# Stacked key and query rows moved on chip by one transfer per slot, rows of maxima by small transfers, two quads' low maxima in fp32

**Profile.** The page is one execution under the profiler, slowest core; times in us unless marked ns, Lnnn a source line. Parts: engine busy times, 40 slices in busy tenths (PEclk is TensorE's granted clock), DMA queues, the critical chain, the costliest instruction groups (busy, mean ns, idle before and its releaser), DMA issues.

```text
span 112.7 us, 3982 instructions; the slowest of 8 cores (110.3 to 112.7 us)
## 1 busy us (share of the span) xinstructions
PE 94.2 (84%) x1646; PEld 55.9 (50%) x1646; DVE 70.3 (62%) x148; ACT 62.7 (56%) x132; POOL 29.7 (26%) x70
## 2 busy tenths in 40 slices
PE   5999689999999558998898876677869999999460
PEld 2346255586766336675453444343334474677340
DVE  0584959968639459378899889898792116013431
ACT  4208893375664345556986585977774446364000
POOL 7903964977020200014100200112000007400211
PEclk9999999999999975599999999975555899999985
DMA  2789997084323884300000000000000000100000
GB/s 64 168 179 215 178 253 216 31 196 141 84 100 112 239 195 125 145 28 3 6 0 6 0 6 0 0 6 0 0 0 6 0 9 0 45 7 6 0 23 23
DMA packets 9259, 7.93 MB, mean 70 GB/s; under 512 B 1998, under 2 KB 8110, under 8 KB 9242
## 3 DMA queue, kind: packets, MB, share of 16 engines
q1 hardware_dynamic: 8954, 7.62, 26.4%
q10 hardware_dynamic: 288, 0.07, 0.3%
HBM read 5.06 MB, written 2.62 MB: 68 GB/s over the span
## 4 chain that ended last, share of the span: by engine, by line
PE 56%; ACT 12%; issue 8%; DMA 6%; DVE 5%; POOL 5%; SPq 4%; POOLq 1%; ACTq 0%; DVEq 0%
PE ps L803 15%; PE ps L771 12%; ACT pr L960 9%; PE ps L596 7%; DMA qs<-q_scr 6%; PE ps L704 6%; POOL xn L504 3%; DVE hm L1065 2%; PE ps L784 2%; PE ps L812 2%; PE ps L649 2%; PE ps L818 2%; PE ps L624 2%; SPq L445 1%; SPq L458 1%
## 5 line engine op out<-in xcount | busy, mean ns | idle before, releaser
L960 ACT ACTIVATE pr<-ps 128x512 f32<-128x512 f32 (+3 forms) x80 | 40.1, 552 | 19.5 <-PE ps L784 12.2
L1065 DVE TENSOR_REDUCE hm<-ps 128x2 f32<-128x1024 f32 (+3 forms) x32 | 31.6, 1022 | 6.6 <-PE ps L704 5.0
L771 PE MATMUL ps<-qs,kb 51*64 51x128 bf16 (+3 forms) x432 | 18.6, 268 | 6.6 <-ACT pr L960 6.6
L803 PE MATMUL ps<-pr,v 128*9 128x128 f32 (+3 forms) x432 | 19.3, 318 | 0.3 <-ACT pr L960 0.3
L771 PEld LDWEIGHTS ps<-qs,kb 51*64 51x64 bf16 x432 | 10.2, 115 | 18.0 <-ACT pr L960 9.1
L1065 DVE TENSOR_REDUCE negm<-ps 128x2 f32<-128x1024 f32 (+3 forms) x16 | 12.5, 822 | 5.8 <-PE ps L711 5.7
L704 PE MATMUL ps<-kb,qs 51*64 51x512 bf16 (+3 forms) x128 | 12.9, 407 | 1.8 <-issue 1.1
L803 PEld LDWEIGHTS ps<-pr,v 128*9 128x9 f32 x432 | 10.1, 91 | 6.8 <-issue 1.3
L704 PE MATMUL ps<-kprod,qm 64*64 64x512 f32 (+3 forms) x128 | 11.1, 439 | 0.5 <-issue 0.5
L567 POOL CAST mcut<-negm 128x8 bf16<-128x8 f32 (+1 forms) x8 | 1.5, 188 | 31.3 <-DVE negm L1070 23.5
L596 PE MATMUL ps<-warm 128*128 128x512 bf16 x24 | 8.1, 511 | 1.2 <-DVE warm L1031 1.2
(11 more groups left out here) (123 smaller groups left out, 128.0 us busy)
## 6 DMA issues: line engine op xcount, KB each, us to landing
k_scr<-kparts SPq DMA_DIRECT2D x2, 384.0 KB, 3.8
kb<-k_scr SPq DMA_DIRECT2D x2, 288.0 KB
rope<-in_rope SPq DMA_DIRECT2D x2, 256.0 KB, 6.2
rope<-in_rope SPq DMA_DIRECT2D x1, 512.0 KB, 6.9
q_scr<-qparts SPq DMA_DIRECT2D x4, 128.0 KB, 3.6
k_scr<-kparts SPq DMA_DIRECT2D x2, 256.0 KB, 3.3
kb<-k_scr SPq DMA_DIRECT2D x2, 192.0 KB
late<-in_late SPq DMA_DIRECT2D x1, 320.0 KB, 4.0
```

The costliest lines, as they stand in the source:

```text
L771: last[c] = pe.matmul(ps[QB * kh:QB * (kh + 1), banks[c], col:col + w], keys, qs[R * c:R * c + ROWS, half, 2 * g + e, at:at + w], start=(c ...
L803: mm = pe.matmul(ps[VQ * i:VQ * i + VC, PV_BANK, at:at + w], v[:, kt, c * PAIRS + 2 * g + e, :], pr[:, n % PR, c, col:col + w], start=(kt ...
L960: act.activation(pr[:, u % PR, c, 0:w], ps[:, S_BANK[S_AT["s", u, c] % S_RING], 0:w], ACT.Exp, scale=SCALE).then_inc(exp_done, 1)
L1065: ins = dve.tensor_reduce(to[:, :, x - xs[0]], ps[:, bank:bank + 2, col:col + n], AX_X, ALU.max, negate=True)
```

**Starting point.**

| | before |
|---|---|
| median of 3 runs | 115.42 us (115.37 to 117.0) |
| the profiled execution's own time | 114.6 us |
| its span, slowest core | 112.7 us |
| spans of the 8 cores | 110.3 to 112.7 us |
| TensorE busy | 94.2 us (84%) |
| VectorE busy | 70.3 us (62%) |
| ScalarE busy | 62.7 us (56%) |
| GpSimd busy | 29.7 us (26%) |
| moved by DMA | 7.93 MB in 9259 packets |

**Task.**

```python
def _L0_attn_ref(x, qkv_w, qkv_b, out_w, out_b):
    qkv = (x @ qkv_w + qkv_b).reshape(Bx, Tx, 3, H, HD).transpose(2, 0, 3, 1, 4)
    q, k, v = (qkv[0], qkv[1], qkv[2])
    ...
    q = _apply_rotary(q, rope)
    k = _apply_rotary(k, rope)
    scores = jnp.einsum('bhqd,bhkd->bhqk', q, k) * scale
    scores = jnp.where(causal_mask, -jnp.inf, scores)
    attn = jax.nn.softmax(scores, axis=-1)
    out = jnp.einsum('bhqk,bhkd->bhqd', attn, v)
    out = out.transpose(0, 2, 1, 3).reshape(Bx, Tx, Dm)
    return out @ out_w + out_b

def _L0_ffn_ref(x, w_freq_real, w_freq_imag, bias):
    w = jax.lax.complex(w_freq_real, w_freq_imag)
    x_freq = jnp.fft.fft(x, axis=-1)
    y_freq = jnp.einsum('bnd,do->bno', x_freq, w)
    return jnp.real(jnp.fft.ifft(y_freq, axis=-1)) + bias

x = x + _L0_attn_ref(_layernorm(x), ...)
x = x + _L0_ffn_ref(_layernorm(x), ...)
```

**Patch.** All stacks are now filled by transfers inside the chip's SBUF: for each half, each of the six slots of q and of k goes from its part's tile to every eighth partition of the stack, for all heads at once. The scratch tensors, the selecting products, their table and their copies are gone; the stacks are first zeroed by GpSimd and take all 64 rows of a side in a product in place of 51. The rows of maxima of batches 0 to 7 are turned together, copied once by one engine to a staging tile, and taken to the stack by two small transfers; only the last batch's rows are copied directly, to a tile of their own, and enter its scores by extra small products with ones. The fp32 maxima are kept for low quads 0 and 1 alone; low quads 2 and 3 take theirs from the stacks. The loads are ordered anew, late layernorm rows are shared between GpSimd and ScalarE, and the orders of all engines are new.

```diff
-DIRECT = (0, 1, 2, 3, 4, 5, 6, 7, 8,)
+DIRECT = (NB - 1,)
 SPLIT_BY_DVE_FROM = NB - 1
-F32_BATCHES = 4
-SEL_QUADS = 2
-
...
-WARM_UPS = (22, 2)
+WARM_UPS = (14, 3, 10)
 
 PE_TEXT = (
-    "x m0 m1 k0 k1 q0 q1 m2 m3 c0 c1 c2 m4 r0 v0 m5 m6 s0 c3 m7 m8 c4 s1 v1 s2 m9 m10 c5 r1 r2 m11 p0.0 s3 t0 r3 m12 s4 m13 s5 m14 f0 s6 m15 f1 m16 s7 m17 "
-    "f2 p1.0 s8 m18 s9 p2.0 s10 m19 f3 t1 r4 m20 s11 m21 s12 p3.0 s13 m22 m23 s14 m24 p4.0 s15 m25 s16 m26 p4.1 s17 m27 s18 m28 r5 m29 p4.2 s19 m30 s20 m31 "
-    "s21 m32 s22 m33 s23 m34 s24 r6 m35 s25 m36 s26 m37 s27 m38 s28 r7 m39 s29 t2 s30 s31 r8 t3 p5.0 s32 t4 a0 p5.1 s33 o0 s34 p5.2 s35 t5 p6.0 s36 p6.1 "
...
-            j = slice(2 * quads[0], 2 * quads[-1] + 2)
-            return (kb[R * c + PART0:R * c + ROWS, half, j].rearrange("r j t -> r (j t)"),
-                    k_scr[half].rearrange("s (c d j) t -> c s d (j t)", c=SIDES, d=HD)[c][:, :, j.start * HALF:j.stop * HALF])
-
-        def q_in_rows(half, quads, c):
-            j = slice(2 * quads[0], 2 * quads[-1] + 2)
-            return (qs[R * c + PART0:R * c + ROWS, half, j].rearrange("r j t -> r (j t)"),
-                    q_flat.rearrange("(h s c d j t) -> h c s d (j t)", h=2, s=SLOTS, c=SIDES, d=HD, j=PAIRS)[half][c][:, :, j.start * HQ:j.stop * HQ])
-
-        def stack_wait(engine, half, g):
-
-            if half == 0 and g < SEL_QUADS:
-                engine.wait_ge(selected[g], 3)
-            else:
-                engine.wait_ge(stack_in[half][next(n for n, f in enumerate(FETCHES[half]) if g in f)], 64)
-                engine.wait_ge(rows_set, 32)
+        def k_rows(half, n):
+            return kb[FIRST_SLOT + n:P:STEP, half].rearrange("r j t -> r (j t)"), kparts[:, half, K_PART[n]]
+
+        def q_rows(half, n):
+            return qs[FIRST_SLOT + n:P:STEP, half].rearrange("r j t -> r (j t)"), qparts[:, half, Q_PART[n]]
+
+        def stack_wait(engine, half):
+            engine.wait_ge(q_in[half], 16 * SLOTS)
+            for h in range(half + 1):
+                engine.wait_ge(k_in[h], 16 * SLOTS)
+            engine.wait_ge(rows_set, 16)
 
         def queries(b, x):
...
 
         def cut_maxima(b):
             n = len(BATCHES[b][2])
-            return mcut[:, b, 0:SIDES * PARTS * n].rearrange("p (c a x) -> p c a x", c=SIDES, a=PARTS)
-
-        def row_places(b, c):
-            g, half, xs = BATCHES[b]
-            at = queries(b, xs[0]).start
-            return qs[R * c:R * c + PARTS, half, 2 * g:2 * g + 2, at:at + len(xs) * QB]
+            return mcut[:, b, 0:SIDES * CUTS * n].rearrange("p (c a x) -> p c a x", c=SIDES, a=CUTS)
 
         def copy_rows(copy, b, c):
             n = len(BATCHES[b][2])
             turned = ps[:, S_BANK[S_AT["r", b] % S_RING], :].bitcast(BF16)
             if b not in DIRECT:
-                return copy(stage[0:SIDES * PARTS * n, b, :], turned[0:SIDES * PARTS * n, 0:P]).then_inc(staged[b], 1)
-            return copy(row_places(b, c).rearrange("a e (x q) -> a e x q", x=n),
+                return copy(stage[0:SIDES * CUTS * n, b, :], turned[0:SIDES * CUTS * n, 0:P]).then_inc(staged[b], 1)
+            return copy(mrow[R * c:R * c + PARTS, :, 0:n * QB].rearrange("a e (x q) -> a e x q", x=n),
                         turned[R * c:R * c + PARTS, 0:n * P].rearrange("a (x e q) -> a e x q", x=n, e=2)).then_inc(rows_in[b], 1)
-
-        def take_selected(engine, u):
-
-            g, which = divmod(u, 3)
-            engine.wait_ge(s_filled, S_AT["c", u] + 1)
-            if which > 0:
-                engine.wait_ge(selected[g], which)
-            bank = S_BANK[S_AT["c", u] % S_RING]
-            engine.wait_ge(tables_set, 1)
-            return g, which, ps[:, bank, :]
 
         def oraw_columns(b):
             g, half, xs = BATCHES[b]
...
             def load_rows(sp, b):
-                n = len(BATCHES[b][2])
+                g, half, xs = BATCHES[b]
+                at = queries(b, xs[0]).start
                 sp.wait_ge(staged[b], 1)
-                stack_wait(sp, BATCHES[b][1], BATCHES[b][0])
-                for c in range(SIDES):
-                    for e in range(2):
-                        sp.dma_start(row_places(b, c)[:, e, :], stage[PARTS * n * c:PARTS * n * (c + 1), b, e * QB:(e + 1) * QB]).then_inc(rows_in[b], 16)
+                for e in range(2):
+                    sp.dma_start(qs[0:P:2 * STEP, half, 2 * g + e, at:at + len(xs) * QB],
+                                 stage[0:SIDES * CUTS * len(xs), b, e * QB:(e + 1) * QB]).then_inc(rows_in[b], 16)
 
...
             sp.dma_start(xk[:, 2:4, :], x_v[:, 2:4]).then_inc(x_in[1], 16)
+            sp.dma_start(wqk[:, 0:2, :].rearrange("p j d -> p (j d)"), first_in[:, D:3 * D]).then_inc(wq_in, 16)
+            sp.dma_start(rope[:, 0, 0:HALF], rope_in[:, 0, 0:HALF]).then_inc(rope_early, 16)
+            sp.dma_start(wqk[:, 2:4, :].rearrange("p j d -> p (j d)"), first_in[:, 3 * D:5 * D]).then_inc(wk_in, 16)
+            sp.dma_start(rope[:, 1, 0:HALF], rope_in[:, 1, 0:HALF]).then_inc(rope_early, 16)
             sp.dma_start(xk[:, 4:8, :], x_v[:, 4:8]).then_inc(x_in[2], 16)
-            sp.dma_start(wqk[:, 0:2, :].rearrange("p j d -> p (j d)"), first_in[:, D:3 * D]).then_inc(wq_in, 16)
-            for j in range(2):
-                sp.dma_start(rope[:, j, 0:HALF], rope_in[:, j, 0:HALF]).then_inc(rope_early, 16)
-            sp.dma_start(wqk[:, 2:4, :].rearrange("p j d -> p (j d)"), first_in[:, 3 * D:5 * D]).then_inc(wk_in, 16)
             for c in range(SIDES):
                 sp.dma_start(mask_k[R * c:R * (c + 1), :], mask_k_in[:, 0:P]).then_inc(masks_done, 16)
                 sp.dma_start(mask_q[R * c:R * (c + 1), :], mask_q_in[:, 0:QB]).then_inc(masks_done, 16)
             sp.dma_start(rope[:, :, HALF:], rope_in[:, :, HALF:]).then_inc(rope_late, 16)
-            for c in range(SIDES):
...
-                sp.dma_start(sel[R * c:R * (c + 1), 0:2 * PARTS * SEL_COLS].rearrange("p (w c) -> p w c", c=SEL_COLS),
-                             sel_in.rearrange("p (w c) -> p w c", w=2 * PARTS)[:, :, 0:SEL_COLS]).then_inc(sel_done, 16)
             sp.dma_start(identb[:], identb_in).then_inc(identb_done, 16)
             sp.dma_start(wv[:], first_in[:, 5 * D:6 * D]).then_inc(wv_done, 16)
-            n = (PAIRS - SEL_QUADS) * HALF
-            for c in range(SIDES):
-                sp.dma_start(kb[R * c:R * c + PARTS].rearrange("r h j t -> r (h j t)")[:, 2 * SEL_QUADS * HALF:],
-                             ones_in.rearrange("r (h t) -> r h t", h=1)[:, :, 0:n].to_broadcast([PARTS, 2, n])).then_inc(rows_set, 16)
+            sp.wait_ge(kb_zeroed, 1)
+            sp.dma_start(kb[0:P:2 * STEP].rearrange("r h j t -> r h (j t)"),
...
+                         ones_in[0:1].rearrange("r (h t) -> r h t", h=1).to_broadcast([SIDES * CUTS, 2, PAIRS * HALF])).then_inc(rows_set, 16)
+            sp.wait_ge(qs_zeroed, 1)
 
             def send_q(half, a):
                 sp.wait_ge((q_part0, q_part1, q_part2)[a], half + 1)
-                for slots in Q_SLOTS[a]:
-                    sp.dma_start(*q_out_rows(half, a, slots)).then_inc(q_sent[half], 16)
+                for n in range(SLOTS):
+                    if Q_PART[n] == a:
+                        sp.dma_start(*q_rows(half, n)).then_inc(q_in[half], 16)
 
             def send_k(half, a):
                 sp.wait_ge((k_part0, k_part1, k_part2)[a], half + 1)
-                sp.dma_start(*k_out_rows(half, a)).then_inc(k_sent[half], 16)
+                for n in range(SLOTS):
+                    if K_PART[n] == a:
+                        sp.dma_start(*k_rows(half, n)).then_inc(k_in[half], 16)
...
             send_q(0, 0)
-            send_q(0, 1)
             send_k(0, 0)
-            send_q(0, 2)
             send_k(0, 1)
             send_k(0, 2)
+            send_q(0, 1)
+            load_rows(sp, 0)
+            send_q(0, 2)
+            send_q(1, 0)
+            send_q(1, 1)
             send_k(1, 0)
-            send_q(1, 0)
             send_k(1, 1)
-            send_q(1, 1)
             send_k(1, 2)
             send_q(1, 2)
-            fetch(0, 0)
-            fetch(1, 0)
-            load_tables()
-            fetch(1, 1)
+            load_rows(sp, 1)
+            load_rows(sp, 2)
+            load_rows(sp, 3)
+            load_rows(sp, 4)
+            load_rows(sp, 5)
+            load_rows(sp, 6)
+            load_rows(sp, 7)
             store(sp, 0)
             store(sp, 1)
...
-            done(pool.memset(kones[:], 0.0))
-            done(pool.memset(sel[:, 2 * PARTS * SEL_COLS:], 0.0))
-            done(pool.memset(kones[0:PARTS, :], 1.0))
-            pool.memset(kones[R:R + PARTS, :], 1.0).then_inc(tables_set, 1)
-            for c in range(SIDES):
-                pool.memset(qs[R * c:R * c + PARTS].rearrange("r h j t -> r (h j t)").bitcast(F32), 0.0).then_inc(rows_zeroed, 1)
-                pool.wait_ge(rows_zeroed, c + 1)
+            pool.memset(ones[:], 1.0).then_inc(ones_set, 1)
```

(149 more changed lines are left out.)

49 lines of the change are left out of this document (9 added, 40 removed), and 13 rows, old and new, of tables (ACT_TEXT, PE_TEXT).

**Effect.** Faster: a run takes 11.0% less time than it did.

The kernel after takes 102.66 us (median of 4 runs, 102.29 to 103.44) against 115.86 us for the kernel before beside it: a ratio of 0.8896, with a 95% interval of 0.8802 to 0.899. The gain of 13.2 us is three times the forecast one of 4.0 us.

What follows compares the result with a forecast made beforehand. The prediction took the wait for the stacks between 30 and 46 us as the bound. It summed 3.5 us for the stacks and 1.5 for work removed, less 1 at new waits: 115.4 less 4 is 111.4 us, range 107.5 to 116.5.

Steps and rivals of the forecast that it cites:

- the wait for the stacks bounds this place: Between 30 and 46 us the kernel waits for its stacks; first product of high maxima at 40.77 us.
- 3 to 4.5 us for the stacks: Without the HBM round trip, high slots in at about 36 us; high work then started near 40.7: gain 3 to 4.5.
- The clock: The granted clock, 0.57 from 40 to 45 us, was expected to dip less there; no time was given for it.
- Savings on TensorE hardly count, since VectorE sets the pace: From 60 to 70 us VectorE is busy 8.93 of 10 us with unchanged maxima, so TensorE savings hardly count there.
- 1.5 us for work removed: Selecting products, most row turning, half the fp32 maxima and row copies fall away, little behind 41 us: 1.5 us gained.
- 1 us lost at new waits: One queue sends all slots, low maxima of quads 2 and 3 await their stack, rows await transfers: 1 us lost.
- The way to the other side: Slots queue behind first maxima and tables, high stack after 42 us, VectorE starves: about 118 us; slower by over 2%: 0.16.

Runs made afterwards that it cites:

- the bare delay: Kernel after with three tiny waited transfers, about 6 us in all, ahead of the high stack's last transfer, without fillers on TensorE: 111.1 us in the median.

**Why the prediction had the direction and a third of the size.**

**The main cause.** Two things carry most of the gain. The stacks of the high half are in 6.5 us earlier: the first high reduction starts at 34.58 in place of 41.05 us (medians of the cores). Moved back by 5.5 us, by a delay of nothing but the last transfer of the high stack and with TensorE kept busy on zeros meanwhile, it gave back 5.8 us of time, and the rest of the kernel took as long as without the delay. And TensorE keeps its full clock: filling the idle stretches of the kernel before with products on zeros, with the stack as late as ever, raised its clock from 0.89 to 0.98 and took it from 116.42 to 111.28 us. The traces add up much the same way. From the first high reduction to the end the cores took 71.2 us before (medians), 67.1 us before with fillers, and 63.8 us after. So 6.5 us come ahead of that point, 4.1 us behind it go with the clock, and the last 3.3 us with less work and another order, which no experiment splits. No run has the early stack with the low clock, so the shares are estimates.

**That the wait for the stacks bounds this place: right.** Before, the last part of the high queries left for the scratch tensor at 27.88 us and its product ran at 40.77; now the last slot leaves at 32.04 and the product runs at 34.45. The transfer of 7.27 us that the prediction read on the chain was one of the low stack of quads 2 and 3, ahead of the high product in TensorE's list; it took the same way, so the step stands. A figure in the Trainium skill's "DMA: Bandwidth & Descriptors" (Anatomy of one DMA — SWDGE (gpsimd) path) bears on it: for transfers issued by GpSimd it gives a fixed part of about 2.0 us, mostly the confirmation that the last byte has landed. Transfers of 512 bytes issued by SyncE took 1.61 to 2.20 us here, near that figure.

**3 to 4.5 us for the stacks: too small.** The measured value is 6.5 us. The high stack was forecast for 36 us and was in use at 34.45. The low slots were forecast for about 28 us, behind the first rows of maxima; those rows were staged at 22.0, the last slot of the low queries left at 23.6, and the first product on a low stack ran at 26.92. Each issue took about 0.6 to 0.7 us, as read.

**The clock: the term that was missing, and the step that failed.** The prediction said only that the dip near 40 us would shrink, and gave it no time; it was worth 4 to 5 us together with the second dip. That larger dip, 0.50 from 74.9 to 88.3 us, it did not mention, though the page's line of clocks shows four slices at 5 there. It followed a stretch in which TensorE was busy 6.46 of 9 us, between waits for ScalarE of 0.29 to 0.60 us. In the kernel after, TensorE is busy 8.00 of the same 9 us and the clock stays at 1.00. Taking out that kernel's fillers left the clock at 0.96 or more on seven cores of eight, so it is mostly its own denser work that holds it. The Trainium skill's page "TensorE: Matmul & The Clock Gate" (Part 1: The HAM clock gate) says that "the default state is throttled, and activity releases the throttle", with states of 1.2 and 2.4 GHz; the stretches at 0.50 and 1.00 agree.

**"Savings on TensorE hardly count, since VectorE sets the pace": wrong for the kernel, and only in part right for the stage.** From the first to the last high reduction it took 40.3 us before and 39.9 after, which looks as said. But with TensorE's clock kept by fillers and nothing else changed it took 38.0, so TensorE's clock did count there. And 30.9 us followed before that were mostly TensorE's own work, 29.1 with the clock kept, and 24.0 after (medians). TensorE does 818 products in place of 727 in the stage now, so less is left behind it.

**1.5 us for work removed: about half of what is left.** What neither the arrival nor the clock explains is 3.3 us, and it holds the new order as well. The old work on rows is not it as far as TensorE and ScalarE go: put back on these two, it left the kernel at 103.2 us against 102.7 and 101.6. With VectorE's copies too it took 108.6 against 101.6 on the same chip: the copies take 2.8 us of VectorE, and one of them, behind maxima in its list, held a bank of scores so long that TensorE stood still for 1.98 us.

**1 us lost at new waits: not seen.** VectorE worked 4.85 of 5 us from 35 to 40, and on the core shown TensorE waited for a stack's transfer once, for 0.24 us.

**The way to the other side** needed a high stack after 42 us. Moved to 38.8 to 42.5 us by force, the kernel still took 108.4 us with its clock kept, and 111.1 us in the median with the bare delay: both are faster than the 116.4 us of the kernel before beside them.

**What to carry to other kernels.**

Read the line of granted clocks along with the busy shares, and price each stretch at 0.50: the stretches ahead of it in which TensorE works in short bursts between waits are worth filling, and here products on zeros alone brought 5.1 us. When one engine seems to pace the main stage, look also at what another leaves for after it: here the stage stayed at 40 us while the tail went from 30.9 to 24.0. And where a buffer must be read by two engines, look at both lists, since the later reader decides when it is free.

**What the runs showed that was not expected.**

- Products that nothing reads made a kernel faster: 38 more of them (1684 on TensorE in place of 1646), 116.42 to 111.28 us.
- A fall of the clock cost far less than half its length. The two falls of the kernel before, some 20 us at 0.50 on the core shown, cost 4 to 5 us together, and one of some 7 us behind a wait of 6 us of TensorE cost about 1 us.
- Seven narrow copies in VectorE's list, 2.8 us in sum, came with a cost of 5 us or more.
- Strided on-chip transfers of 128 KB, to every eighth partition, landed in 3.4 us and those of 64 KB in 2.3 us (medians), while the legs through HBM, of 64 to 384 KB, took 3.2 to 3.8 us for the way out alone.
